# Filling a slot table with pad rows first, instead of writing its pads by indirect transfers

**Profiler page.** The page is one execution under the profiler, slowest core; times in us unless marked ns, Lnnn a source line. Parts: engine busy times, 40 slices in busy tenths (PEclk is TensorE's granted clock), DMA queues, the critical chain, the costliest instruction groups (busy, mean ns, idle before and its releaser), DMA issues.

```text
span 2901.8 us, 49177 instructions
## 1 busy us (share of the span) xinstructions
PE 2444.2 (84%) x9404; PEld 1414.5 (49%) x9404; DVE 2064.8 (71%) x5456; ACT 1254.3 (43%) x3412; POOL 1461.4 (50%) x1461
## 2 busy tenths in 40 slices
PE   5877307888818999989997999999999996999986
PEld 2566302222205666654445677777777782333342
DVE  8999603444478999981116799999999985666648
ACT  2688400000005655552326677777777770001012
POOL 4777777777716666640001333333333315777720
PEclk9999758999969999999997899999999997999999
DMA  4222237777736777750001444444444416777741
GB/s 151 72 62 59 64 93 220 209 208 209 199 89 207 216 215 220 209 136 0 0 0 63 134 124 134 123 133 123 134 127 130 127 59 200 207 206 207 206 77 55
DMA packets 209686, 392.33 MB, mean 135 GB/s; under 512 B 99552, under 2 KB 101216, under 8 KB 209504
## 3 DMA queue, kind: packets, MB, share of 16 engines
q0 software_dynamic: 101376, 313.88, 38.7%
q1 hardware_dynamic: 103648, 69.46, 8.7%
q10 hardware_dynamic: 4608, 8.39, 0.8%
HBM read 337.74 MB, written 32.77 MB: 128 GB/s over the span
## 4 chain that ended last, share of the span: by engine, by line
PE 53%; DMA 12%; DVE 9%; issue 6%; DVEq 2%; ACT 1%; POOL 1%; SPq 0%; POOLq 0%; ACTq 0%
PE bank L997 10%; PE bank L1207 8%; PE bank L1209 6%; DMA gath<-projected,idx 6%; DMA gath<-nodes,idx 4%; PE bank L1094 4%; PE bank L1081 4%; PE bank L1057 3%; PE bank L1179 2%; PE bank L1180 2%; PE bank L1167 2%; PE bank L1211 2%; DVE msg L1524 1%; PE bank L1031 1%; DVE stats L1449 1%
## 5 line engine op out<-in xcount | busy, mean ns | idle before, releaser
L446 POOL DMA_INDIRECT gath<-nodes,idx x864 | 842.5, 975 | 728.9 <-issue 215.7
L997 PE MATMUL bank<-gath,small 128*128 128x512 f32 x576 | 310.9, 640 | 178.5 <-DMA gath<-projected,idx 159.0
L1440 DVE TENSOR_TENSOR acc<-acc,bank 128x512 f32 x288 | 196.8, 683 | 284.7 <-PE bank L997 283.8
L789 ACT ACTIVATE scaled<-wbuf,slot 128x128 f32<-128x128 f32 x1152 | 364.0, 386 | 0.0
L997 PE MATMUL bank<-gath,wbuf 128*128 128x512 f32 x576 | 294.3, 619 | 49.4 <-DVE wbuf L1419 24.9
L446 POOL DMA_INDIRECT gath<-projected,idx x288 | 273.8, 951 | 88.2 <-PE bank L997 48.8
L1209 PEld LDWEIGHTS bank<-prod,scaled 128*128 128x128 f32 x1728 | 238.1, 191 | 138.3 <-issue 138.3
L433 POOL DMA_INDIRECT slots_by_dst<-stage_d,drow x256 | 255.4, 998 | 81.0 <-issue 74.0
L1207 PE MATMUL bank<-prod,scaled 128*128 128x512 f32 x576 | 294.5, 593 | 0.0
L997 PEld LDWEIGHTS bank<-gath,small 128*128 128x128 f32 x576 | 89.6, 191 | 399.1 <-issue 317.1
L1209 PE MATMUL bank<-prod,scaled 128*128 128x128 f32 x1728 | 239.3, 275 | 0.0
(11 more groups left out here) (239 smaller groups left out, 4765.4 us busy)
## 6 DMA issues: line engine op xcount, KB each, us to landing
gath<-nodes,idx POOLq DMA_INDIRECT x864, 3.7
acc<-slots_by_dst SPq DMA_DIRECT2D x36, 320.0 KB, 4.0
last_parts<-last_hi SPq DMA_DIRECT2D x72, 128.0 KB
last_parts<-last_lo SPq DMA_DIRECT2D x72, 128.0 KB
stage_d<-in_edge_attr SPq DMA_DIRECT2D x32, 256.0 KB
gath<-projected,idx POOLq DMA_INDIRECT x288, 3.7
x_res<-in_x SPq DMA_DIRECT2D x1, 4096.0 KB, 16.4
projected<-small ACTq DMA_DIRECT2D x16, 256.0 KB, 2.0
```

What stands on the lines that cost most here:

```text
L446: pool.indirect_dma_start(gath[k][:, :], None, source, bass.IndirectOffsetOnAxis(ap=idx[:, h, k:k + 1], axis=0))\
L789: nc.scalar.activation(scaled[j % 4][:, m, :], oh2[:, k, :], ACT.Copy, scale=y[:, m:m + 1])\
L997: nc.tensor.matmul(bank[j // 2 % 4][:, :], oh[:, k, :], gath[k][:, :], start=j % 2 == 0, stop=j % 2 == 1)\
L1440: v.tensor_tensor(at, at, bank[j // 2 % 4][:, :], ALU.add).then_inc(sem(f"L{L}_acc"), 1)
```

**Timings so far.**

| what | value |
|---|---|
| median time | 2906.35 us |
| span of the profiled execution | 2901.8 us |
| its own busy times: PE, DVE, ACT, POOL | 2444.2, 2064.8, 1254.3, 1461.4 us |
| features in SBUF, first copy of them by ScalarE | 19.55 us |
| first pad transfer issued by GpSimd | 45.86 us |
| first edge transfer issued by GpSimd | 108.02 us |
| accumulator of layer 0 begins to be zeroed | 331.71 us |
| first gather of layer 0 issued by GpSimd | 444.36 us |

**Computes.**

```python
edge_index = jnp.stack([src, dst])
deg = jnp.maximum(jax.ops.segment_sum(jnp.ones(dst.shape, jnp.float32), dst, num_segments=2048), 1.0)
x = _layernorm(x + _L0_gnn_ref(x, L0_gnn_weight, src, dst, edge_weight), axis=-1)
x = _layernorm(x + _L1_gnn_ref(x, edge_attr_64, edge_index, ...), axis=-1)
x = _layernorm(x + _L2_gnn_ref(x, edge_attr_4, edge_attr_8, edge_index, ...), axis=-1)
x = _layernorm(x + _L3_gnn_ref(x, src, dst, deg, ...), axis=-1)

# layer 0
h = jnp.einsum('nf,ef->ne', x, weight)
msgs = vals[:, None] * h[col]
out = jax.ops.segment_sum(msgs, row, num_segments=N_NODES)
```

**Change tried.** The pad rows are no longer computed or scattered. A tile of 8 pad rows per partition is written over the whole table (11.8 MB) by one plain transfer, with the tile read 36 times; edge transfers wait for it. The loads of the features and weights move from SP's queue to ScalarE's, behind the fill. Ranking uses 16 fused add-and-mask operations, one per bin, and a tree of additions over bins.

```diff
@@ sync
-            load(x_res[:, :, :], a["x"].rearrange("(n p) d -> p n d", p=P), "s_x")
-            load(w0, a["w0"].rearrange("(k p) n -> p k n", p=P), "s_w0")
-            (and the other weights of layers 0 to 2)
+            sp.wait_ge(sem("s_padrow"), 1)
+            filled = slots_d_v.rearrange("p (a t) c -> p a (t c)", t=H8)
+            load(filled, expand(pad_d[:, :, :].rearrange("p t c -> p (t c)"), 1, ST // H8), "s_fill")
             sp.wait_ge(sem("s_rows"), 1)
@@ gpsimd
-            pool.wait_ge(sem("s_pad"), 2)
-            for k in range(PADS):
-                pool.wait_ge(sem("s_rows"), 1)
-                pool.indirect_dma_start(slots_d, bass.IndirectOffsetOnAxis(ap=pad_row[:, k:k + 1], axis=0),
-                                        pad_d[:, :], None).then_inc(sem("s_pads"), 16)
+            pool.wait_ge(sem("s_fill"), 16)
             turns(pool, ETURNS, scatter)
@@ scalar
+            act.wait_ge(sem("s_small"), 3)
+            act.wait_ge(sem("s_fill"), 16)
             load(x_res[:, :, :], a["x"].rearrange("(n p) d -> p n d", p=P), "s_x")
             load(w0, a["w0"].rearrange("(k p) n -> p k n", p=P), "s_w0")
...
@@ vector, bins
-                step(v.tensor_tensor(count, count, expand(off[:, :], 2, ET), ALU.add))
-                step(v.tensor_tensor(is_bin, count, is_bin, ALU.mult))
-                step(v.tensor_reduce(rank[:, :], is_bin.rearrange("p b t -> p t b"), AX.X, ALU.add))
-
-                step(v.tensor_copy(hi_i[:, :], rank[:, :]))
+                for b in range(NT):
+                    v.scalar_tensor_tensor(is_bin[:, b, :], count[:, b, :], off[:, b:b + 1], is_bin[:, b, :], ALU.add, ALU.mult)\
+                        .then_inc(sem("s_rank"), 1)
+                dve.wait_ge(sem("s_rank"), turn * NT + NT)
+                for half in (8, 4, 2):
+                    step(v.tensor_tensor(is_bin[:, 0:half, :], is_bin[:, 0:half, :], is_bin[:, half:2 * half, :], ALU.add))
+                step(v.tensor_tensor(hi_i[:, :], is_bin[:, 0, :], is_bin[:, 1, :], ALU.add))
@@ vector, bins, turn 0
-                    step(v.tensor_copy(held[:, :], bank[1][:, 0:NT]))
...
-                    step(v.scalar_tensor_tensor(pad_row[:, :], pad_lane[:, :], float(ST), pad_row[:, :], ALU.mult, ALU.add))
```

More of the change, by code:

```diff
@@ L146, in build @@
         slots0 = acc[:, 8192:8192 + 4 * ST].rearrange("p (t c) -> p t c", c=4)
-        pad_in = acc[:, 11264:11264 + PADS * NT].rearrange("p (t b) -> p t b", b=NT)
         acc_n = acc[:, 0:NT * D].rearrange("p (n d) -> p n d", d=D)
@@ L154, in build @@
         hi_f = sb("hi_f", [P, ET], F32, s0)
-        rank = sb("rank", [P, ET], F32, s0)
         row = sb("row", [P, ET], I32, s0)
@@ L165, in build @@
         ones = sb("ones", [P, P], F32, s0)
[L166 to L172, removed]
+        pad_d = sb("pad_d", [P, H8, ROW], F32, s0)
         before = sb("before", [P, NT], F32, s0)
@@ L302, in _, with stage_edges @@
-            sp.wait_ge(sem("s_rows"), 1)
+            sp.wait_ge(sem("s_padrow"), 1)
+            filled = slots_d_v.rearrange("p (a t) c -> p a (t c)", t=H8)
+            load(filled, expand(pad_d[:, :, :].rearrange("p t c -> p (t c)"), 1, ST // H8), "s_fill")
+            def stage_edges(i, h):
+                t0 = i * U + h * H8
+                s = sem(f"s_stage_d{h}")
+                sp.dma_start(stage_d[:, h, :, 0:EA],
+                             a["edge_attr_64"].rearrange("(p t) c -> p t c", p=P)[:, bass.ds(t0, H8), :]).then_inc(s, 16)
+                sp.dma_start(stage_d[:, h, :, EA:ROW], edge_small[:, bass.ds(t0, H8), :]).then_inc(s, 16)
@@ L304, in stage_dst, with stage_rows @@
+            def stage_rows(i, h):
+                sp.dma_start(drow[:, h], row[:, bass.ds(i * U + h * H8, H8)]).then_inc(sem(f"s_stage_d{h}"), 16)
             def stage_dst(i):
                 for h in range(2):
-                    t0 = i * U + h * H8
                     wait(sp, sem(f"s_scat_d{h}"), i * (16 * H8))
                     gate(sp)
-                    s = sem(f"s_stage_d{h}")
-                    sp.dma_start(stage_d[:, h, :, 0:EA],
-                                 a["edge_attr_64"].rearrange("(p t) c -> p t c", p=P)[:, bass.ds(t0, H8), :]).then_inc(s, 16)
@@ L312, in stage_dst @@
-                    sp.dma_start(stage_d[:, h, :, EA:ROW], edge_small[:, bass.ds(t0, H8), :]).then_inc(s, 16)
-                    sp.dma_start(drow[:, h], row[:, bass.ds(t0, H8)]).then_inc(s, 16)
-            turns(sp, ETURNS, stage_dst)
+                    stage_edges(i, h)
+                    stage_rows(i, h)
+            sp.wait_ge(sem("s_rows"), 1)
+            for h in range(2):
+                stage_edges(0, h)
+                stage_rows(0, h)
+            with sp.Fori(1, ETURNS - 1) as i:
+                stage_dst(i)
@@ L318, in _ @@
+            stage_dst(ETURNS - 1)
             sp.wait_ge(sem("L0_mm"), NT)
@@ L321, in _ @@
             load(w2, a["L1_gnn_W2"].rearrange("(k p) n -> p k n", p=P), "s_w1")
-            sp.wait_ge(sem("s_pads"), 16 * PADS)
             for h in range(2):
@@ L408, in _ @@
         def _(pool):
-            pool.memset(pad_d[:, :], 0.0).then_inc(sem("s_pad0"), 1)
+            pool.memset(pad_d[:, :, :], 0.0).then_inc(sem("s_pad0"), 1)
             pool.iota(iota[:, :], [[1, ST]], 0, 0, True).then_inc(sem("s_iota"), 1)
-            pool.iota(pad_n[:, :], [[1, PADS]], 0, PADS, True).then_inc(sem("s_iota"), 1)
             pool.wait_ge(sem("s_pad0"), 1)
-            pool.memset(pad_d[:, EA + C_LOC:EA + C_LOC + 1], -1.0).then_inc(sem("s_pad"), 1)
+            pool.memset(pad_d[:, :, EA + C_LOC], -1.0).then_inc(sem("s_padrow"), 1)
             pool.memset(edge_small[:, :, :], 0.0).then_inc(sem("s_pad"), 1)
@@ L484, in _ @@
             act.wait_ge(sem("s_attr"), 32)
-            act.wait_ge(sem("s_pad"), 2)
+            act.wait_ge(sem("s_pad"), 1)
             nc.scalar.activation(edge_small[:, :, C_EF:C_EF + EF], ef_in, ACT.Copy).then_inc(sem("s_small"), 1)
@@ L494, in _, with load @@
             nc.scalar.activation(w_hi[:, :], w_in[:, :], ACT.Copy).then_inc(sem("s_vals"), 1)
+            def load(dst, src, name):
+                act.dma_start(dst, src).then_inc(sem(name), 16)
             act.wait_ge(sem("s_small"), 3)
+            act.wait_ge(sem("s_fill"), 16)
+            load(x_res[:, :, :], a["x"].rearrange("(n p) d -> p n d", p=P), "s_x")
+            load(w0, a["w0"].rearrange("(k p) n -> p k n", p=P), "s_w0")
+            for k in range(2):
+                load(we_f[EA * k:EA * k + EA, :], a["L1_gnn_W_e"], "s_we")
+            load(be[:, :], a["be"], "s_we")
+            load(bn_in[:, :], a["bn"], "s_we")
+            load(eps1[:, :], a["eps"], "s_we")
+            for k in range(2):
+                load(wup[:, k, :], a[f"L2_gnn_W_up{k}"], "s_wup")
             act.wait_ge(sem("s_x"), 16)
@@ L1308, in bins @@
                 step(v.tensor_copy(hi_f[:, :], hi_i[:, :]))
-                dve.wait_ge(sem("s_pad"), 2)
+                dve.wait_ge(sem("s_pad"), 1)
                 step(v.tensor_copy(loc, lo_i[:, :]))
```

**Forecast.** GpSimd's chain of indirect transfers was taken to bound the kernel up to layer 0's first gather. Ending 66 us earlier, less about 22 us of hold-ups, it gains 44 us: 2862 us, range 2846 to 2890 us.

**After the run.** The edit saved 1.7% of the run time.

The kernel after takes 2857.14 us (median of 4 runs, 2853.93 to 2859.19), the kernel before 2906.54 us beside it (4 runs, 2905.1 to 2907.9): 49.4 us less, a ratio of 0.9831 with a 95% interval of [0.9817, 0.9844].

A forecast was written before the change was run, and what follows sets the result against it.

The forecast's parts named there:

- Until layer 0's first gather, GpSimd's chain of indirect transfers sets the end.: Before layer 0's first gather: GpSimd's transfers bound the kernel; no other compute engine works from 345 to 444 us.
- The edge transfers start 66 us earlier, near 42 us.: Start of GpSimd's edge transfers: later of rows and fill, with stage loads behind the fill; near 42 instead of 108.02 us.
- The rows were forecast at 34 us: Rows of the edges: ready near 34 us, through some 7 us less ranking and 4 us less pad arithmetic.
- The fill lands near 36 us, at the rate of the loads.: Plain store of pad rows over the table: 11.8 MB at the loads' best 390 GB/s, landed near 36 us.
- The rate worked out from a small store: Strongest way to a slower kernel: fill at 131 GB/s lands near 95 us, gaining 13 us; at half that, 2983 us.
- 22 us are given back, since early transfers are held up beside VectorE's ranking.: GpSimd's edge transfers: starting early, they are held up while VectorE ranks the sources, costing about 22 us of 66.
- the hold-ups among the pad transfers, some 20 us: Pad transfers before the change: 62 us against 42 us at usual pace, so 20 us held up, mostly staying.
- Features 35 us later, accumulator ready near 372 us, still not on the path.: Features' side of layer 0: features near 55 instead of 19 us, accumulator near 372 us, still ahead of gathers at 400 us.

**Why the prediction was right.**

The forecast was 2862 us (2846 to 2890), the measurement 2857.14 us against 2906.54 us before. The path and the main cause were as forecast; several terms of the sum were not, and one of them was met for another reason. The main cause of the 49.4 us: 32 indirect pad transfers are no longer issued by GpSimd, whose serial chain of indirect transfers sets the start of layer 0's gathers. With 32 such transfers put back into the new kernel, to tables that nothing reads, it lost 40.0 us of the gain and its first gather left 41.44 us later. Most of the rest is the cheaper ranking, which put alone into the old kernel saved 5.7 us (7.85 us of chain). The other way round, the old ranking put back into the new kernel, with the features held so that they did not get in front of the first rows, cost 8.85 us of chain. So the transfers and the ranking together are 49.3 to 50.3 us of chain, and the first gather moved by 49.97 us, from 444.36 to 394.39 us.

- *Until layer 0's first gather, GpSimd's chain of indirect transfers sets the end.* Right. In the new trace too only GpSimd works in the 30 us before the first gather.
- *The edge transfers start 66 us earlier, near 42 us.* Right: 108.02 to 41.23 us, 66.79 us. It is made of 62.16 us of pad transfers, 9.03 us by which the rows come earlier, and 4.40 us lost because the first transfer now stands 5.42 us behind the rows (1.02 us before), waiting for the loads of its rows. The rows were forecast at 34 us and came at 35.81 us: the new ranking saves 5.3 us a turn (11.2 against 16.5 us), not 7. What ended last was forecast to be the fill, with these loads behind it; in fact the fill had landed 3 us before the first transfer, and the loads of the rows ended last. In the kernel with the old ranking and the features held, where the rows came at 40.85 us and the fill had landed before them, the first transfer stood 5.10 us behind the rows, much the same as the 5.42 us here. So the start near 42 us came out right partly by luck.
- *The fill lands near 36 us, at the rate of the loads.* It landed at 38.2 us. The rate, 390 GB/s (the best slice of the loads has 398), was a little low for this store, which ran at 413 to 416 GB/s; what made it late is its beginning: by 9 us the core had moved 1.99 MB in all, about as much as the loads issued ahead of the fill (1.97 MB), and the fill, issued at 3.08 us, had hardly begun. The rate worked out from a small store (256 KB in 2.0 us, 131 GB/s) would have been wrong by a factor of three: at 415 GB/s the bytes of that store take 0.6 us of its 2.0 us (an estimate). This was the largest risk of the forecast and it did not come about.
- *22 us are given back, since early transfers are held up beside VectorE's ranking.* Right in kind, too large: the 256 edge transfers took 353.16 us instead of 336.34 us, 16.8 us longer. This term is most of the 5 us between forecast and measurement. The forecast took the hold-ups among the pad transfers, some 20 us, as they were. In fact the new ranking holds up less: the transfers beside it took 2.87 and 2.02 us where those beside the old one took 4.87 and 4.15 us. That the hold-ups are real was shown by a kernel whose first edge transfer waited for the end of VectorE's two passes over 4096 elements: it started 16.74 us later, and its first gather left only 5.88 us later.
- *Features 35 us later, accumulator ready near 372 us, still not on the path.* The first half holds: ScalarE's first copy moved from 19.55 to 54.20 us. (The forecast's own terms, 339 and 35, add up to 374.) The accumulator was ready at 360.9 us, 11 us sooner than forecast. The delay of the features came through in full: with the features loaded ahead of the fill, first copied at 19.98 us, the accumulator was ready at 326.2 us, 34.7 us earlier. What the forecast left out is that this same side gains 12.4 us (338.6 to 326.2 us) from VectorE's ranking, which comes earlier and is cheaper. In the old kernel TensorE stood 9.37 us in the middle of the projection for the counts of the sources (first line below); in the new one the counts had been there since 57 us when TensorE came to them at 91.91 us (second line).

```profile
66.12 0.61 PE L929 MATMUL bank<-rcount,tri 128*128 128x16 f32 x2 [9.37 <-DVE rcount L1318]
91.91 0.29 PE L932 MATMUL bank<-rcount,tri 128*128 128x16 f32 x2
```

That the features' side has slack is seen in the new trace, where 33.5 us lie between the accumulator and the first gather, and with the features ahead of the fill the kernel was 7.55 us slower in spite of its earlier accumulator, since the fill and the loads of the rows behind it came later.

One thing the forecast did not see: the order of the two queues stood on a margin of 2.4 us. The loads of the first rows are issued at 35.91 us, the features at 38.27 us. With the old ranking put back the rows came at 40.85 us, behind the features, and the first edge transfer left at 60.84 us; with the features held until those loads had landed it left at 45.95 us, which was worth 3.51 us at the first gather.

**What to carry to other kernels.**

Where a serial issuer of indirect transfers sets the end, count its instructions: constant rows that it writes are better written by one plain transfer over the whole table, even at nine times the bytes (11.8 MB against 1.3 MB, 32 times 128 rows of 320 bytes), if the start has idle DMA time. Before moving work to an earlier time, look at what it will run beside: a start 16.7 us earlier was worth 5.9 us, because the issuer stood beside VectorE's long passes. And when large loads are moved behind another transfer, make the small loads that the path needs go ahead of them by a wait, not by timing; here their order moved the start of the chain by 14.89 us and the first gather by 3.51 us.

**What the runs showed of the hardware.**

Which VectorE operations hold up an indirect transfer's issue is seen in one stretch of the kernel before. GpSimd and VectorE there, by the timeline:

```profile
69.09 4.87 POOL L456 DMA_INDIRECT slots_by_dst<-pad_d,pad_row  x1 [0.30 <-issue]
74.27 4.15 POOL L456 DMA_INDIRECT slots_by_dst<-pad_d,pad_row  x1 [0.30 <-issue]
78.73 0.95 POOL L456 DMA_INDIRECT slots_by_dst<-pad_d,pad_row  x1 [0.30 <-issue]
```
```profile
68.71 4.42 DVE L1328 TENSOR_TENSOR acc<-acc,off 128x4096 f32<-128x4096 f32 x1
73.17 4.42 DVE L1329 TENSOR_TENSOR acc<-acc 128x4096 f32<-128x4096 f32 x1
77.63 7.23 DVE L1330 TENSOR_REDUCE rank<-acc 128x256 f32<-128x4096 f32 x1
```

Two operands from SBUF: the transfer ends only with the operation (69.09 + 4.87 = 73.96 us and 74.27 + 4.15 = 78.42 us, each 0.8 us behind the operation's end). A reduction with one operand, though the longest of the three: 0.95 us, nothing held. The running count (8.69 us), whose two operands are one and the same SBUF tile, held a transfer in the same way, 8.36 us in the new kernel, ending 0.8 us behind it. The Trainium skill, "SBUF — State Buffer", section "Who interferes with whom", says that a VectorE instruction with two SBUF inputs contends with a GpSimd instruction that reads SBUF, and that a reduction never does on this chip. The trace agrees with both, if an indirect transfer, whose indices lie in SBUF in this kernel, is taken as an instruction that reads SBUF. The same section also tells of a probe in which an operation on two tensors did not stall a transfer; for the indirect transfers here the measurement decides, and they were held. That the index read is the point of contention was not tried.

A store of 11.8 MB in runs of 2560 bytes moved at 413 to 416 GB/s, a little faster than the loads of features, at most 398 GB/s in the old kernel (slices of 3 us in both). The Trainium skill, "DMA: Bandwidth & Descriptors", section "Specifications", gives 435 GB/s as the ceiling of the path to SBUF and about 358 GB/s as the limit of device memory for one core, half of what two cores share; the fill passed the second and stayed under the first, in a program on one core.

With 4 MB of features issued on ScalarE's queue 2.6 us before and the weights following, four of SP's six plain loads of 4 to 256 KB took 3.8 to 4.9 us each to issue; with the features held back all six took 0.4 to 1.1 us. Behind the fill of 11.8 MB on SP's own queue, with the features long landed, three such loads took 10.61, 3.93 and 6.80 us. So in these runs SP's issue was slow behind large transfers that had not yet landed, on its own queue or on another. Whether the issuing or the moving was the narrow place was not separated.
